# Differential attention: where GpSimd's four rotary products and VectorE's halves of them stand in the slots

**Trace summary.** The page is one execution under the profiler, slowest core; times in us unless marked ns, Lnnn a source line. Parts: engine busy times, 40 slices in busy tenths (PEclk is TensorE's granted clock), DMA queues, the critical chain, the costliest instruction groups (busy, mean ns, idle before and its releaser), DMA issues. The chain is left out here.

```text
span 4155.8 us, 60060 instructions
## 1 busy us (share of the span) xinstructions
PE 3644.2 (88%) x19256; PEld 2608.9 (63%) x19256; DVE 2894.2 (70%) x5451; ACT 1889.9 (45%) x3887; POOL 1612.6 (39%) x1485
## 2 busy tenths in 40 slices
PE   4888877999599999998899779887889899999998
PEld 3555556888488888887788634444566455554666
DVE  5777656666566666645656568886889767676898
ACT  3565543344355555544344344443223366666332
POOL 3766726444456666633644311101002444441000
PEclk8999978999899999998899979998999999999999
DMA  5999902455100000001355400001201345441000
GB/s 137 299 257 268 301 22 92 149 184 167 52 16 19 19 19 19 18 2 43 100 184 164 161 21 21 21 11 24 39 0 31 90 101 114 103 113 27 11 15 15
DMA packets 228872, 358.32 MB, mean 86 GB/s; under 512 B 36482, under 2 KB 132850, under 8 KB 221810
## 3 DMA queue, kind: packets, MB, share of 16 engines
q1 hardware_dynamic: 204038, 265.38, 21.6%
q0 software_dynamic: 24544, 89.36, 8.8%
HBM read 173.82 MB, written 172.20 MB: 83 GB/s over the span
## 5 line engine op out<-in xcount | busy, mean ns | idle before, releaser
L2888 DVE TENSOR_REDUCE ab_nmx<-banks 128x1 f32<-128x512 f32 x512 | 329.6, 685 | 135.0 <-PE banks L2675 133.1
L2819 ACT ACTIVATE ab_pt<-banks 128x512 f32<-128x512 f32 x512 | 283.4, 600 | 161.7 <-PE banks L2685 153.4
L1736 POOL TENSOR_TENSOR lb_pq<-lb_pq,lb_rr 128x512 f32<-128x512 f32 x192 | 206.4, 1078 | 305.0 <-DVE lb_rr L1597 301.7
L1462 ACT ACTIVATE lb_pq<-banks,lb_nmx 128x256 f32<-128x256 f32 x384 | 178.9, 471 | 229.3 <-DVE lb_nmx L1592 226.2
L2685 PE MATMUL banks<-ab_qT,ab_kT 128*128 128x512 f32 x512 | 252.7, 499 | 5.0 <-ACT ab_pt L2819 5.0
L358 ACT ACTIVATE da_pt<-banks 128x512 f32<-128x512 f32 (+1 forms) x384 | 179.2, 536 | 128.0 <-PE banks L270 123.9
L1592 DVE TENSOR_REDUCE lb_nmx<-banks 128x2 f32<-128x512 f32 x192 | 131.2, 683 | 148.8 <-PE banks L1314 147.1
L2675 PE MATMUL banks<-ab_kT,ab_qT 128*128 128x512 f32 x512 | 208.3, 410 | 15.5 <-DVE ab_nmx L2888 9.9
L285 PE MATMUL banks<-da_pt,da_vx 128*64 128x512 f32 (+3 forms) x1024 | 167.0, 471 | 34.8 <-POOL da_pt L578 30.9
L576 POOL TENSOR_TENSOR da_pt<-da_pt,w_da_tri 128x384 f32<-128x384 f32 x128 | 149.0, 1164 | 88.0 <-ACT da_pt L358 87.9
L2464 PE MATMUL banks<-w_f_dT,f_hT 128*128 128x256 f32 x768 | 178.3, 382 | 4.0 <-ACT f_hT L2500 4.0
(11 more groups left out here) (534 smaller groups left out, 11160.6 us busy)
## 6 DMA issues: line engine op xcount, KB each, us to landing
moe_xs<-zero SPq DMA_DIRECT2D x71, 512.0 KB, 10.8
moe_ys<-zero SPq DMA_DIRECT2D x71, 512.0 KB, 10.9
moe_a_w_raw<-in_moe_w SPq DMA_DIRECT2D x48, 512.0 KB, 4.1
moe_b_w_raw<-in_moe_w SPq DMA_DIRECT2D x48, 512.0 KB, 3.9
da_spill<-da_hi SPq DMA_DIRECT2D x128, 128.0 KB, 2.4
ab_spill<-ab_hi SPq DMA_DIRECT2D x128, 128.0 KB, 2.4
ab_qT<-ab_spill POOLq DMA_DIRECT2D x32, 392.0 KB, 5.8
ab_kT<-ab_spill POOLq DMA_DIRECT2D x32, 392.0 KB, 5.3
```

What stands on the lines that cost most here:

```text
L1462: nc.scalar.activation(pq[:, n % RING, t, :], ps[:, S_BANK + n % 2, 2 * P * t:2 * P * t + 2 * P], ACT.Exp, bias=nmx[:, n % RING, t:t + 1], ...
L1736: nc.gpsimd.tensor_tensor(pq[:, n % RING, :, :], pq[:, n % RING, :, :], bcast(rr[:, n % RING, :], 2, 2 * P), ALU.mult).then_inc(s_p, 1)
L2819: nc.scalar.activation(pt[:, s % RING, :], ps[:, EXP_BANK + s % 3, :], ACT.Exp, scale=AB_D ** -0.5).then_inc(s_e, 1)
L2888: nc.vector.tensor_reduce(nmx[:, g % 2, col:col + 1], ps[:, MAX_BANK + n % 3, :], op=ALU.max, axis=AX.X, negate=True).then_inc(s_mx, 1)
```

**Timings so far.**

| what | value |
|---|---|
| time, median of 3 runs | 4164.72 us (4163.69 to 4166.96) |
| the profiled execution: its time, its span | 4157.56 us, 4155.8 us |
| TensorE matmul busy, whole span | 3644.2 us (88%) |
| VectorE, ScalarE, GpSimd busy, whole span | 70%, 45%, 39% |
| 366 to 394 us: busy PE, DVE, ACT, POOL | 21.90, 24.12, 12.90, 21.09 us of 28 |
| 377 to 382 us: busy PE, DVE, ACT, POOL; granted clock | 1.42, 3.93, 0.70, 5.00 us of 5; 0.65 |
| 382 to 388 us: busy PE; granted clock | 5.66 us of 6; 0.72 |
| 394 to 429 us: busy PE; granted clock | 32.87 us of 35; 1.00 |
| "swap" (L599), 32 of them: shortest, median, longest | 1275, 1596, 1731 ns |
| "rope" (L511 and L515), medians | 1475 and 1327 ns |

**Reference program.**

```python
def rmsnorm(x):
    return x * jax.lax.rsqrt(jnp.mean(x * x, axis=-1, keepdims=True) + RMS_EPS)
def apply_rotary(x, cos, sin):
    d = x.shape[-1] // 2
    x1, x2 = (x[..., :d], x[..., d:])
    c = cos[None, :, None, :]
    s = sin[None, :, None, :]
    return jnp.concatenate([x1 * c + x2 * s, -x1 * s + x2 * c], axis=-1)
...
q = apply_rotary(rmsnorm(q), cos, sin)
k = apply_rotary(rmsnorm(k), cos, sin)
...
scores = jnp.einsum('bhqd,bhkd->bhqk', q, k)
scores = jnp.where(causal[None, None], scores, -jnp.inf)
attn = jax.nn.softmax(scores.astype(jnp.float32), axis=-1).astype(scores.dtype)
```

**Change tried.** GpSimd's "swap" jobs move from slots -19, -19, -18, -17 to -19, -18, -17, -16 of their batch, and VectorE's "rope" jobs from -18, -18, -17, -17 to -18, -17, -16, -15. Work, buffers and waits are the same.

```diff
     vector_table = [(-39, "stats", 0), (-33, "normal", 0), (-28, "xlo", 0), (-25, "sum", 0), (-24, "sum", 1), (-23, "sum", 2), (-22, "sum", 3),
                     (-20, "rms", 0), (-20, "scaled", 0), (-20, "scaled", 1), (-19, "scaled", 2), (-19, "scaled", 3),
-                    (-18, "rope", 0), (-18, "rope", 1), (-17, "rope", 2), (-17, "rope", 3),
+                    (-18, "rope", 0), (-17, "rope", 1), (-16, "rope", 2), (-15, "rope", 3),
                     (20, "mean", 0), (21, "centre", 0), (22, "square", 0), (23, "var", 0), (27, "scale", 0)]
     scalar_table = [(-37, "row", 0), (-21, "rms", 0), (27, "std", 0)]
     pool_table = [(-29, "xhi", 0), (-26, "square", 0), (-25, "square", 1), (-24, "square", 2), (-23, "square", 3),
-                  (-19, "swap", 0), (-19, "swap", 1), (-18, "swap", 2), (-17, "swap", 3),
+                  (-19, "swap", 0), (-18, "swap", 1), (-17, "swap", 2), (-16, "swap", 3),
                   (-9, "stack", 0), (-9, "stack", 1), (-1, "stack", 2), (-1, "stack", 3)]
```

**Forecast.** TensorE, nearly full, sets the pace except in one roughly ten-microsecond place per batch. 2.5 + 2.2 + 1.5 - 1 = about 5.2 us in six batches, less 1.5 us: about 27 us, so 4138 us, 8 in 10 between 4122 and 4157.

**Outcome.** About level: a run takes 0.15% less time than it did.

| | before | changed |
|---|---|---|
| time, median of 20 runs each | 4161.65 us | 4155.01 us |
| ratio, 95% interval | | 0.9985 (0.9978 to 0.9992) |
| profiled execution: time, span | 4157.56, 4155.8 us | 4159.68, 4157.9 us |
| next stage's first transfer issued at | 561.76 us | 556.80 us |
| first "swap" of batches 2, 4, 6, 7 | 127.34, 247.58, 370.71, 430.58 us | 123.56, 242.81, 364.94, 424.78 us |

The kernel became 6.6 us faster by its medians, where 27 us were forecast (from the 4164.72 us of three runs). The runs of one kernel spread over 14 to 21 us, and not in this stage alone: the profiled execution of the changed kernel is 2 us longer than that of before although its stage ends 5.0 us sooner. Batches are counted from 0.

What follows compares the result with a forecast made beforehand.

Steps and rivals of the forecast that it cites:

- The chain of GpSimd shorter by the third product and its wait: Between two batches of heads: third product (1.6 us) and VectorE wait (0.7 us) leave the chain, values start 2.5 us earlier.
- The clock holds and the values take 2.4 instead of 4.5 us: At the values matmul after the triangle: with a short wait the clock should hold, giving back up to 2.2 us.
- VectorE reaches the bank before TensorE asks for it: At the bank VectorE empties after the values: two rotary halves now stand behind it, 1.5 us more gained.
- The transposes of the rotated rows wait up to 1 us for the fourth half: At the four transposes: the fourth half ends later, about when TensorE arrives, costing up to 1 us a batch.
- 1.5 us lost in the prologue: In the prologue: the next batch's normalisation now precedes two halves, 1.5 us taken off the gain.
- Six batches at 5.2 us: Gain of about 5.2 us a batch in six batches; the first two were said to have no triangles there.
- The strongest way to the other side: Fourth half ends some 4 us after TensorE arrives, stalls transposes, drops clock; 1 us a batch lost, 4172 us; slower: 0.05.

**Why the prediction was wrong.**

The main cause of the measured outcome: the change cut GpSimd's chain as forecast, and the stage gave most of it back in a new wait, because VectorE's normalisations came to run beside GpSimd, where they are held up. The 24 normalisations between 60 and 500 us took 10.8 us before and 36.2 us after. TensorE's wait for the bank emptied behind them rose in four batches from 6.2 to 14.8 us, and in a fifth, where another instruction empties the bank, from 1.7 to 5.2 us. In the last batch, which has no normalisation, the third rotary half was held up in the same way (3.5 us instead of 0.69 us at best), and TensorE waited 5.0 us where it had not waited before. Together that is 17.1 us against 20.1 us saved at the triangles. When only the form of the normalisation was changed, to one that is slower alone (0.60 to 0.62 us each with GpSimd idle, where the old one takes 0.40 us) but was not held up by GpSimd, the four of a batch took 2.2 instead of 5.7 us, and the stage ended 10.6 us sooner (546.2 against 556.8 us). When they were only moved two slots later, it ended 15.7 us sooner, at 541.1 us, and the kernel took 0.9967 of the time before (0.9952 to 0.9981). Both trials kept the 5.0 us in the last batch; with GpSimd's third and fourth product cut to an eighth, no wait of this kind was above 2.0 us.

The measured 4155.01 us lie inside the range of the forecast, 4122 to 4157 us, but near its slow end and with a quarter of the gain.

Step by step, as the prediction had them:

- The chain of GpSimd shorter by the third product and its wait, 2.5 us a batch: right. It went from 9.8 to 7.1 us; the wait of the values from 4.01 to 1.29 us. Two parts of the sum were off and cancelled by luck: the second product took 1.32 us instead of 1.7, the second triangle 2.31 us instead of 1.9.
- The clock holds and the values take 2.4 instead of 4.5 us: right, 2.37 us.
- VectorE reaches the bank before TensorE asks for it, 1.5 us: this is the step that failed. The prediction named only the two rotary halves that no longer stand ahead of the bank, and gave the normalisations, which still do, no cost beyond that of their old place (1.5 us); with that VectorE would have been in time, by 0.5 us. In the new place they took 5.7 us beside GpSimd, and the wait was 3.70 us, where it had been 1.56 us and none was forecast. The clock that held for the values then fell one wait later: the twelve matmuls behind the bank took 0.41 us each instead of 0.28 us.
- The transposes of the rotated rows wait up to 1 us for the fourth half: from batch 2 on they didn't. In the batch whose first "swap" starts at 364.94 us the fourth half was through by 387.73 us, the transposes began at 389.12 us. In batch 1 they waited, 1.46 us.
- 1.5 us lost in the prologue: by the first "swap" of batch 1 it was 0.7 us (73.57 instead of 72.88 us).
- Six batches at 5.2 us: that makes 31.2 us, and less the prologue's 1.5 us 29.7 us, so the 27 us were summed wrongly. There were also seven batches with a triangle in the way: batch 1 waited 3.12 us for it before and not at all after. The batch that starts at 364.94 us gained 1.5 us (22.9 to 21.4 us) instead of 5.2, and even this was not kept everywhere: between the first "swap" of batch 4 and that of batch 7 the changed kernel gained 1.0 us in all (from 4.8 to 5.8 us ahead), and at the stage's end it was 5.0 us ahead. Most of what it gained came early, 4.5 us between batches 1 and 2 (0.7 us behind to 3.8 us ahead), where the prediction saw no gain. Where the small later losses arise is traced in one batch only: between 407 and 413 us the sum of attention parts (L468), 0.35 us at best, took 2.38 us beside GpSimd, GpSimd's next squares then waited for VectorE, and TensorE waited 1.47 us for a triangle where it had waited 0.18 us.

The strongest way to the other side, by which the change would lose time, named a stall of about 4 us at the transposes; the stall was at the bank in front of them.

The trace before did hold a warning: the same rotary halves took 0.68 us in some places and 1.48 or 1.88 us in others, and the normalisations 1.51 us in one batch and 3.30 us in another, in each case longer beside busy GpSimd. Read as spread, it was missed.

In the Trainium skill, the page "SBUF — State Buffer", section "SBUF: two separate sides", says that VectorE and GpSimd share one pair of ports by an exclusive lock, which a VectorE operation takes in a two-port mode or with two SBUF inputs. The runs agree as to who is held up: the one-input fp32 normalisation of 0.40 us was, the 1.08 us reductions were not, and the two-input rotary halves were (0.68 us at best, up to 3.51 us in the changed kernel). The section of the Trainium skill also says that the one who starts first holds the pair "for the whole instruction". What was measured is longer: in the trial that cut GpSimd's third and fourth product to an eighth, one normalisation took 3.86 us, over the ends of several GpSimd instructions. By the Trainium skill's page "Advanced Engine Details and Errata", section "VectorE Performance Modes", the fast two-port mode needs the outermost sizes of input and output to be both even, or odd and equal; the trial with 3x85 read and 255 written agrees, as its shortest time rose from 231 to 397 ns and it was no longer held up.

Summed again with the measured terms, with 5.7 us for the normalisations VectorE empties the bank 4.2 us later than the prediction counted, and the sum comes out at about 2.5 + 2.2 - (3.7 - 1.6) - 1.4 = 1.2 us a batch (the last term is the 1.4 us that the stretch from the bank to the next values took longer at the lower clock, 5.75 instead of 4.38 us), 7.2 us in six batches and 5.7 us less the prologue's 1.5: close to the 5.0 us of the stage, but partly by luck. The sum fits the batch it was read from (1.5 us gained); of the 5.0 us, 4.5 us came between the first "swap" of batch 1 and that of batch 2, and the later batches hardly added to them.

**What to carry to other kernels.**

Before an instruction of VectorE is moved, look at what GpSimd does in the new place. In this kernel a one-input fp32 instruction over contiguous columns (the normalisation), and one with two SBUF inputs (the rotary half), had at worst to be costed there as lasting until GpSimd's back-to-back work ends, and not by the duration in the old place: the four normalisations were through 0.5 us behind the end of that work in the batch whose first "swap" starts at 364.94 us, and 0.8 us behind it in the trial that cut two products short. One and the same line with two durations in the profile is the sign to look for. If such an instruction stands before something that TensorE waits for, put it behind that (here 15.7 us sooner at the end of the stage) rather than spread work evenly over slots.

**What the runs showed of the hardware.**

- A waiting VectorE isn't let in at every end of a GpSimd instruction. In the trial that cut two of GpSimd's products short, with GpSimd at work back to back, one normalisation, 0.40 us when it isn't held, took 3.86 us, over the issue of a transfer, two short products, one triangle and the larger part of another. In the changed kernel one beside the rotation of batch 2 took 3.80 us, and a rotary half of batch 7 took 3.51 us.
- When one was let in, it ended right behind the end of a GpSimd instruction: at 376.92, 379.14 and 379.60 us, with GpSimd's ends at 376.76, 378.98 and 379.44 us.
- GpSimd pays too, but hardly while VectorE is held up: its product took 1.30 and 1.34 us while VectorE's normalisations were held up, 1.27 us while VectorE waited in the kernel before, and 1.72 us where VectorE's scaling with two SBUF inputs ran beside it.
- A slower form can be the faster one: reading every third column, the normalisation took 0.60 to 0.64 us instead of 0.40 us (397 instead of 231 ns for the very first), and the stage was 10.6 us shorter for it. Why it needed up to 642 ns for 255 columns was not explained by a run here.
